# A graph-attention layer and a mixture of experts on one core: another order of work in each slot

## The diff under test

In the attention part, the first layer norm of batch b+2 and the turning of its x are ordered in the middle of batch b, ahead of the row factor's steps or beside them, where before they stood at its end and at the head of the next; the bank plan follows. The nine weight splits stand at the end of batch 0 and at two slots of each of the batches 1 to 4, where before eight stood in the batches 0 and 1. GpSimd scatters a batch in two halves with the adjacency load of batch b+2 between them, and all loads of x are issued at the start. The first layer norm is grouped in five groups instead of four. In the expert part four shared tiles stand first (before: two); shared tiles are loaded three tiles ahead into three buffers (before: two ahead, two buffers); the pairs of the end are loaded in two groups of four behind the tile loads (before: eight at once ahead of them), the store of the last batch and the tails come later, and in the last tiles a third rounding of `hf` per tile is ScalarE's.

```diff
-    order = [("s", 0), ("s", 1)]
-    for i in range(6):
-        order += [("r", 2 * i), ("r", 2 * i + 1), ("s", 2 + i)]
-    order += [("r", i) for i in range(12, TALL)]
+    order = [("s", c) for c in range(4)]
+    for i in range(4):
+        order += [("r", 2 * i), ("r", 2 * i + 1), ("s", 4 + i)]
+    order += [("r", i) for i in range(8, TALL)]
...
-    NXS, NXC, NYS, NM, NYL = 3, 2, 6, 12, 8
+    NXS, NXC, NYS, NM, NYL = 3, 3, 6, 12, 8
...
+    def act_high(k, c):
+        return c % 2 == 1 or (c == 2 and k >= TAIL)
...
-        LN1 = [(0, 1), (1, 2), (2, 5), (5, NB)]
+        LN1 = [(0, 1), (1, 2), (2, 3), (3, 5), (5, NB)]
...
-            for b in range(2, 5):
+            for b in range(2, NB):
                 load_x(b)
             raw_weights(0)
-            weights(0)
-            weights(1)
             row_factor(1)
-            for b in range(5, NB):
-                load_x(b)
-            weights(2)
-            weights(3)
-            weights(4)
...
-            weights(5)
-            row_factor(2)
-            store_x2(0)
-            weights(6)
-            weights(7)
-            weights(8)
-            for b in range(2, NB - 1):
+            raw_weights(1)
+            for b in range(1, NB - 1):
+                if b < 5:
+                    weights(2 * b - 2)
+                elif b == 5:
+                    weights(E)
                 row_factor(b + 1)
                 store_x2(b - 1)
+                if b < 5:
+                    weights(2 * b - 1)
             store_x2(NB - 2)
...
-                if k == 2:
+                if k == 6:
                     store_x2(NB - 1)
-                if k == 6:
+                if k == 11:
                     tails()
...
+                if routed(k + 2):
+                    load_tile(k + 2)
+                if k + 3 < K and not routed(k + 3):
+                    load_tile(k + 3)
                 if k == TAIL + 3:
                     for r in range(NYS):
                         sp.wait_ge(s_ysc[r], 16 * TB * len(range(r, TALL, NYS)))
-                    for c in range(NYL):
-                        load_y(c)
-                if k + 2 < K:
-                    load_tile(k + 2)
+                if TAIL + 3 <= k < TAIL + 5:
+                    for c in range(4):
+                        load_y(4 * (k - TAIL - 3) + c)
...
-            for b in range(NB):
-                if b == 0:
-                    split_low(0)
-                    rstd1(2)
-                    for i in range(1, 4):
-                        split_low(i)
-                if b >= 1:
-                    rstd2(b - 1)
-                if 1 <= b < NB - 1:
-                    load_adj(b + 1)
-                if b == 1:
-                    split_low(4)
-                    rstd1(3)
-                    for i in range(5, 8):
-                        split_low(i)
-                if b == 2:
-                    split_low(8)
+            rstd1(2)
+            rstd1(3)
+            load_adj(2)
+            rstd1(4)
+            for b in range(1, NB):
+                rstd2(b - 1)
+                if 2 * b - 2 <= E:
+                    split_low(2 * b - 2)
                 if b >= 2:
-                    scatter(b - 2, 0, 2 * NT)
-                if b >= 1:
-                    gate_power(b - 1)
+                    gate_power(b - 2)
+                    scatter(b - 2, 0, NT)
+                if 2 * b - 1 <= E:
+                    split_low(2 * b - 1)
+                if b + 2 < NB:
+                    load_adj(b + 2)
+                if b >= 2:
+                    scatter(b - 2, NT, 2 * NT)
...
-                    if jt == 1 and b >= 2:
+                    if jt == 1 and b + 1 < NB:
+                        spread_max(b + 1)
+                    if jt == 2 and b >= 2:
                         ranks(b - 2)
-                    if jt == 2 and b + 1 < NB:
-                        spread_max(b + 1)
-                    if jt == 4 and b + 1 < NB:
+                    if jt == 3 and b + 1 < NB:
                         factor_T(b + 1)
-                    if jt == 4 and b >= 1:
+                    if jt == (3 if b else 6) and b + 2 < NB:
+                        xn_T(b + 2)
+                    if jt == 5 and b >= 1:
                         x2_T(b - 1)
                     if jt == 6 and b >= 1:
                         logits(b - 1)
-                    if jt == 7 and b + 2 < NB:
-                        xn_T(b + 2)
...
-            SPLITS = [(0, 1), (0, 3), (0, 5), (0, 7), (1, 1), (1, 3), (1, 5), (1, 7), (2, 1)]
+            SPLITS = [(0, 7)] + [(b, jt) for b in range(1, 5) for jt in (5, 7)]
...
-                    if jt == 0 and 1 <= b and b + 1 < NB:
-                        xn_copy(b + 1)
                     if n + 2 < NB * NT:
                         over(n + 2)
-                    if jt == 1 and b + 1 < NB:
+                    if jt == 0 and b + 1 < NB:
                         wh_copy(b + 1)
+                    if jt == (1 if b else 4) and b + 2 < NB:
+                        norm1(b + 2, 0)
+                        norm1(b + 2, 1)
+                    if jt == 2 and b + 1 < NB:
+                        factors(b + 1)
                     if jt == 3 and b + 1 < NB:
-                        factors(b + 1)
+                        factor_copy(b + 1)
...
-                    if jt == 4 and b + 1 < NB:
-                        factor_copy(b + 1)
+                    if jt == (4 if b else 7) and b + 2 < NB:
+                        xn_copy(b + 2)
                     if jt == 5 and b >= 1:
                         x2_copy(b - 1)
-                    if jt in (4, 6) and b + 2 < NB:
-                        norm1(b + 2, jt // 2 - 2)
```

More of the change, by code:

```diff
@@ L81, in gnn_moe_layer @@
                 plan(("pr", b + 1, g), 5 + g)
+            plan(("mx", b + 1), 6)
         if b >= 2:
@@ L84, in gnn_moe_layer @@
         if b + 1 < NB:
-            plan(("mx", b + 1), 6)
             plan(("cT", b + 1), 7)
-        if b >= 1:
-            plan(("x2", b - 1, 0), 5)
-            plan(("x2", b - 1, 1), 6)
-            plan(("lg", b - 1), 7)
         if b + 2 < NB:
@@ L93, in gnn_moe_layer @@
             plan(("xn", b + 2, 1), 6)
-    plan(("rk", NB - 2), 7)
+        if b >= 1:
+            plan(("x2", b - 1, 0), 7)
+            plan(("x2", b - 1, 1), 5)
+            plan(("lg", b - 1), 6)
     for k in range(K + 2):
@@ L99, in gnn_moe_layer, with highs @@
             plan(("xT", k + 1), 6)
-        if k == 1:
+        if k == 0:
+            plan(("rk", NB - 2), 7)
+        if k == 3:
             plan(("x2", NB - 1, 0), 6)
             plan(("x2", NB - 1, 1), 7)
-        if k == 2:
+        if k == 4:
             plan(("lg", NB - 1), 7)
-        if k == 3:
+        if k == 5:
             plan(("rk", NB - 1), 7)
+    def act_high(k, c):
+        return c % 2 == 1 or (c == 2 and k >= TAIL)
+    def highs(k, c, by_act):
+        return sum(act_high(m // NC, m % NC) == by_act for m in range(NC * k + c + 1))
     ctx = ExitStack()
@@ L307, in weights @@
             def weights(i):
-                if i + 1 <= E:
+                if 2 <= i + 1 <= E:
                     raw_weights(i + 1)
@@ L335, in _ @@
             row_factor(0)
-            for b in range(2, 5):
+            for b in range(2, NB):
                 load_x(b)
             raw_weights(0)
-            weights(0)
-            weights(1)
             row_factor(1)
-            for b in range(5, NB):
-                load_x(b)
-            weights(2)
-            weights(3)
-            weights(4)
-            sp.wait_ge(*freed("bT"))
+            sp.dma_start(xrows[TRASH:ROWS, :].rearrange("(p k) d -> p k d", k=TB), zrow[:, :, :]).then_inc(s_trash, 16)
             with nc.allow_non_contiguous_dma(reason="the biases once"):
@@ L350, in _ @@
                     sp.dma_start(wsplit[:, :, a, 2 * F:].rearrange("e p w -> p e w"), bw[:, 0:E, a, :]).then_inc(s_bw, 16)
-            sp.wait_ge(s_zero, 1)
-            sp.dma_start(xrows[TRASH:ROWS, :].rearrange("(p k) d -> p k d", k=TB), zrow[:, :, :]).then_inc(s_trash, 16)
-            weights(5)
-            row_factor(2)
-            store_x2(0)
-            weights(6)
-            weights(7)
-            weights(8)
-            for b in range(2, NB - 1):
+            raw_weights(1)
[4 more added lines that the diff above has]
+                    weights(E)
                 row_factor(b + 1)
                 store_x2(b - 1)
+                if b < 5:
+                    weights(2 * b - 1)
             store_x2(NB - 2)
@@ L399, in load_y @@
                 sp.dma_start(yl[:, c % NYL, :, :, :], yrows[2 * c * T:2 * (c + 1) * T, :].rearrange("(p k c) d -> p k c d", k=TB, c=2)).then_inc(s_yl[c % NYL], 16)
-            load_tile(0)
-            load_tile(1)
+            for k in range(3):
+                load_tile(k)
             sp.wait_ge(s_tabA, 1)
@@ L538, in _ @@
             load_adj(1)
-            for b in range(NB):
-                if b == 0:
-                    split_low(0)
```

(89 more changed lines are left out.)

## The program it belongs to

```python
# x (8, 1024, 128), adj (8, 1024, 1024) int32, 8 experts, hidden width 512
h = layernorm(x); Wh = h @ W
e = leaky_relu((Wh @ a1)[:, :, None] + (Wh @ a2)[:, None, :], 0.2)
alpha = softmax(where(adj == 0, -inf, e)); alpha = where(isnan(alpha), 0, alpha)
x = x + alpha @ Wh
h = layernorm(x)
shared = gelu(h @ W1s + b1s) @ W2s + b2s
top 2 of softmax(h @ Wr), weights made to sum to 1 -> mask (zero elsewhere)
private[e] = gelu(h @ W1p[e] + b1p[e]) @ W2p[e] + b2p[e]
out = x + shared + sum over e of mask[e] * private[e]
```

## Where the time went without the edit

| | before |
|---|---|
| time, median of 3 runs (lowest to highest) | 753.52 us (747.12 to 754.6) |
| the profiled execution's own time | 756.6 us |
| its span | 754.8 us |
| TensorE / VectorE / ScalarE / GpSimd busy | 606.5 / 485.0 / 458.2 / 387.6 us |
| mean granted TensorE clock, share of full speed | 0.917 |
| data moved by DMA | 131.29 MB |

### Its profile

How to read it: one execution, slowest core, us unless ns; L and a number is a source line. 1 busy time by engine, 2 the same in 40 slices (tenths; PEclk the granted TensorE clock), 3 DMA queues, 4 the chain that set the end, 5 groups by cost and what they waited for, 6 DMA issues and landing times.

```text
span 754.8 us, 12228 instructions
## 1 busy us (share of the span) xinstructions
PE 606.5 (80%) x3772; PEld 510.5 (68%) x3772; DVE 485.0 (64%) x1178; ACT 458.2 (61%) x780; POOL 387.6 (51%) x400
## 2 busy tenths in 40 slices
PE   3762772969697796948777999999999999999775
PEld 3662672969687696936566777777777777777554
DVE  3351664565647566874685666776777677667887
ACT  3633655656565763544565777786777778777452
POOL 5014442756574755766167533435556555655632
PEclk9886795989898998988999999999999999999887
DMA  7744986837283654342366555547667676741676
GB/s 172 206 102 161 261 171 249 192 101 156 78 207 68 169 105 122 97 166 93 112 213 195 186 179 173 171 155 246 210 222 240 208 224 217 234 154 46 251 224 220
DMA packets 51482, 131.29 MB, mean 174 GB/s; under 512 B 11896, under 2 KB 16682, under 8 KB 49370
## 3 DMA queue, kind: packets, MB, share of 16 engines
q1 hardware_dynamic: 40026, 96.67, 39.9%
q0 software_dynamic: 11392, 33.85, 17.9%
HBM read 110.94 MB, written 38.15 MB: 198 GB/s over the span
## 4 chain that ended last, share of the span: by engine, by line
PE 33%; DVE 19%; DMA 17%; ACT 13%; issue 9%; SPq 4%; POOL 4%; DVEq 0%; ACTq 0%; POOLq 0%
PE bank L643 7%; PE bank L707 5%; PE bank L709 5%; PE bank L708 5%; DMA wst<-wsplit 4%; DVE hl L1237 4%; PE bank L758 4%; PE bank L610 4%; DMA crows<-csb 3%; ACT xn L804 3%; ACT hf L952 3%; DMA crow<-crows 3%; DVE hh L1235 2%; ACT hh L786 2%; DVE adjm L1247 2%
## 5 line engine op out<-in xcount | busy, mean ns | idle before, releaser
L568 POOL DMA_INDIRECT yrows<-adjm,yslot x156 | 158.8, 1018 | 148.4 <-DVE adjm L1247 98.7
L1237 DVE TENSOR_TENSOR hl<-hf,hh 128x512 fp32r<-128x512 f32 x220 | 155.9, 708 | 103.3 <-ACT hh L786 99.5
L643 PE MATMUL bank<-WhA,PT 128*128 128x129 f32 x1024 | 137.9, 291 | 24.4 <-DVE PT L1040 17.3
L952 ACT ACTIVATE hf<-bank,wst 128x512 f32<-128x512 f32 x156 | 107.4, 689 | 77.2 <-PE bank L709 71.5
L525 POOL DMA_INDIRECT xrows<-xn,sslot x128 | 124.9, 976 | 52.5 <-issue 42.2
L1040 DVE SCALAR_TENSOR_TENSOR PT<-R,Bc,bank 128x1024 f32<-128x1024 f32 x64 | 81.6, 1278 | 107.8 <-ACT R L876 82.2
L643 PEld LDWEIGHTS bank<-WhA,PT 128*128 128x128 f32 x1024 | 129.2, 205 | 26.5 <-DVE PT L1040 19.4
L876 ACT ACTIVATE R<-crow,nBc,Dc 128x1024 f32<-128x1024 f32 x64 | 78.2, 1230 | 98.5 <-DVE PT L1040 50.7
L952 ACT ACTIVATE hf<-bank,bw 128x512 f32<-128x512 f32 x64 | 43.8, 685 | 52.9 <-PE bank L709 52.8
L786 ACT ACTIVATE hh<-hf 128x512 fp32r<-128x512 f32 x110 | 69.5, 632 | 3.5
L707 PE MATMUL bank<-hh,wst 128*128 128x512 f32 x156 | 68.0, 436 | 0.0
(11 more groups left out here) (176 smaller groups left out, 1123.7 us busy)
## 6 DMA issues: line engine op xcount, KB each, us to landing
wst<-wsplit SPq DMA_DIRECT2D x78, 514.0 KB, 4.2
adjm<-in_adj_dram POOLq DMA_DIRECT2D x16, 1024.0 KB, 11.8
xs<-xrows SPq DMA_DIRECT2D x39, 264.0 KB, 4.7
wsplit<-wst SPq DMA_DIRECT2D x8, 1024.0 KB, 5.1
adjm<-yrows SPq DMA_DIRECT2D x16, 512.0 KB, 4.9
res<-in_x_dram SPq DMA_DIRECT2D x8, 512.0 KB, 5.8
crow<-crows SPq DMA_DIRECT2D x8, 512.0 KB, 4.6
xcols<-x2T SPq DMA_DIRECT2D x8, 512.0 KB, 5.8
```

The costliest lines, as they stand in the source:

```text
L568: pool.indirect_dma_start(yrows, bass.IndirectOffsetOnAxis(ap=yslot[:, i % NM, t:t + 1], axis=0), ys[:, i % NYS, t, :], None, bounds_check ...
L643: i = pe.matmul(at[t // 3][:, t % 3, :], PT[:, n % 2, t * P:(t + 1) * P], WhA[:, b % 2, jt, :], start=(jt == 0 and t % 3 == 0), stop=(jt = ...
L952: act.activation(hf[:, g % 3, :], hps[g % NC][:, :], ACT.Gelu, bias=bias(k, 0, c)).then_inc(s_hf, 1)
L1237: dve.tensor_tensor(hl[:, c, :], hf[:, g % 3, :], hh[:, c, :].bitcast(F32), ALU.subtract).then_inc(s_hl, 1)
```

## On the chip

The kernel now needs 7.3% less time.

| | before | after |
|---|---|---|
| time, median (lowest to highest) | 752.43 us (747.12 to 754.6) | 696.74 us (694.97 to 698.92) |
| ratio to before, with its 95% interval | | 0.9271 (0.9214 to 0.9328) |
| the profiled execution, its span | 756.6 us, 754.8 us | 694.97 us, 693.1 us |
| TensorE / VectorE / ScalarE / GpSimd busy | 606.5 / 485.0 / 458.2 / 387.6 us | 593.3 / 481.4 / 463.8 / 389.7 us |
| mean granted TensorE clock | 0.917 | 0.959 |

What follows compares the result with a forecast made beforehand. In attention no engine was taken to be full, with TensorE idling behind waits. The terms 27 - 4 + 21 + 8 + 5 = 57 us gave 696 us, put at 702 as some turn into other waits; range 682 to 730 us.

Steps and rivals of the forecast that it cites:

- the first two batches: First two attention batches: with weight splits moved to the batch's end and spread, about 33 us each, 27 us saved.
- The middle batches: Six attention batches: earlier normalizing, turning of x and row factor give back 3.5 us each, 21 us; added splits cost 4.
- The expert part: Expert tiles: four shared tiles first hide a wait, about 8 us; near the end a shared tile's load goes first, 5.
- The strongest way to the other side: Attention: adjacency loads issued later lie bare in six batches, 71 us lost, 767 us; slower by over 1% 0.06.

## Review

### Why the prediction was right, and where its terms were off

The kernel went from 752.43 to 696.74 us; forecast were 702 us, in a range of 682 to 730. The direction and the sum were right, the sum in part by luck: in the traces the first two batches gave 46.0 us instead of 27, all that lies behind them in attention 14.7 instead of 17, and the experts 0.8 instead of 13, so the errors nearly cancel.

**The main cause.** Two parts of the change together made the kernel faster: most of the weight splits left the first two attention batches, and the layer norm and turning of the next batch moved ahead. With the spread of the splits alone the kernel took 727.0 us (24.4 less than the 751.4 of the kernel before beside it); with all of the change but the spread 729.7 us (21.6 less); with both 55.7 us less. That is 9.7 more than the two together, uncertain by some 7 us going by the intervals of the three ratios. With the spread alone the first two batches are short (30.0 and 31.4 us instead of 54.0 and 46.2), but the four behind them get 3 to 5 us longer. Without the spread, the first three batches take 129.4 us together instead of 135.5, and the next three fall from 100.6 to 80.5 us.

**The first two batches** were to give 27 us. They gave 46.0 us. The term was too small because the only wait named was ScalarE's for the first weight load. It was put at 17.50 us, which is the length of the load on the chain; ScalarE itself idled 8.98 us for it. The same splits held the kernel in two more places: the row factor of the next batch stood in SyncE's queue behind the store of split weights, 11.3 us in batch 0 and 11.5 us in batch 1, and further weight loads were waited for as the first was (6.44 and 9.45 us when the row factor no longer stood). When the row factor's two transfers alone were issued ahead of those stores, the kernel took 740.0 us instead of 751.4: 11.4 us, half of the 22.8 us that they had stood, because the other waits then ended last. What of the rest is the weight loads' and what the later layer norm's (8.49 us of waiting for its factors in that run) was not taken apart. The stretches that the prediction read, 44.6 and 48.9 us, were also cut elsewhere than at the batch's own start; cut from one projection to the next they were 54.0 and 46.2 us. Of the 46.0 us, 6.8 are TensorE's shorter busy time, at a granted clock of 0.94 to 0.99 instead of 0.75 to 0.80, a term that the sum did not have.

**The middle batches** were to give 3.5 us each in six batches, 21 us, less 4 for the splits added to three of them: 17 us. They gave 14.7 us, 8.4 in four batches and 6.3 in the last two. The mechanism was right: before, TensorE waited in a batch 2.5 to 3.7 us for the normalized x and 2.3 to 2.9 us for the turned x, and these waits are gone. But both terms were too small. With all of the change but the spread of the splits, three such batches took 26.4 to 27.3 us instead of 33.1 to 34.0, 6.7 us each: 4.3 us less idle time, and 2.4 us less busy time at a granted clock of 1.00 instead of 0.90. The splits took most of that back: 31.7 to 32.5 us in the same three batches of the changed kernel, 15.4 us for the three, where 4 us were given for all. The trace shows what holds them there: GpSimd makes a power for the gates right behind a split's subtraction, and TensorE waits 2.60 to 3.21 us a batch behind it, against 0.5 us at most where no split stands; the rest is mostly longer busy time. Taking the subtractions off GpSimd did not give it back: with them on VectorE the kernel took 720.8 us, and 713.5 us with a later adjacency load, both slower than the changed kernel's 696.7; in both traces ScalarE met new waits of 12 to 17 us for weights, and the price of GpSimd's queue alone stays open.

**The expert part** was to give 8 us at its start, where four shared tiles were to hide the wait for the first routed rows, and 5 at its end. The end gave 6.9 us between tiles 49 and 55; the new place of the pair loads and ScalarE's third rounding changed there together and were not taken apart. The start gave nothing. The step that failed is the reading of TensorE's idle 11.2 us between 360 and 400 us as that wait. It stood there 3.0 us for the last batch's routing, 3.2 us behind a table that VectorE makes and 2.8 us behind the tails; for the first routed rows it waited only 2.5 us, at 339.5 us. With four shared tiles first, the routing and the table come two tiles later with the same 3.0 and 3.2 us, so a lead of 7.7 us at the third tile is gone at the fifth. The eight tail stores cost in both kernels: the next tile's load, behind them in SyncE's queue, was waited for 3.56 us before and 4.75 us after. At the twelfth tile, with all of this paid, the changed kernel is 5.7 us behind, of which the later tails explain about 1; the rest was not taken apart. Together the expert part gave 0.8 us in the traces, and changed alone it took the kernel to 753.4 us, 0.5% more than the one beside it.

**The strongest way to the other side**, adjacency loads lying bare for 71 us, did not come: TensorE idled 0.0 us ahead of all 512 turnings of the mask, although a load now takes 13.2 us in the median instead of 11.8. The adjacency load's place seems to matter for another transfer, though no run changed it alone: with the subtractions on VectorE and both loads issued at 144.5 us, ScalarE waited 16.94 us for weights, and 1.82 us where the adjacency load came 4.7 us behind them.

### What to carry to other kernels

A queue that issues transfers in program order belongs to the step that is needed soonest: look for the time between the moment when a transfer's source is ready and its issue, for a transfer that ends last. Work that can be done at any time (here the split of weights) can be spread thin, but its price is the wait that it adds in the stage it moves to (here GpSimd's queue ahead of the gates), so price it with the other changes in place. A wait removed at the start of a stage is won only if the first item of the steady rhythm comes earlier too, so count it there. An idle stretch is no price for one wait: list what ends the idle time in it before giving it to a cause.

### What the runs showed of the hardware that was not expected

- A load of two halves of 256 KB, issued at 144.0 and 144.5 us together with an adjacency load (two of 1,024 KB as they land) from another queue, let ScalarE start 19.3 us after its issue; with the adjacency load 4.7 us later it was 4.2 us. The traces of the kernel after and of the two kernels with the subtractions on VectorE agree: for the four such loads with an adjacency load issued up to 2.8 us ahead of the second half or up to 0.7 us behind it, ScalarE started 14.3 to 19.3 us after its issue; for the eight with the adjacency load 1.05 us or more behind, 3.8 to 5.5 us. No run changed the order of these two loads alone. The Trainium skill's page "DMA: Bandwidth & Descriptors", section on queues, rings and completion order, says that each DMA engine takes turns between the queues it has work for, a packet at a time. That agrees with a load being slowed by another queue's, but no run here shows how the packets took turns, or what the size of the weights' pieces had to do with it.
- The granted clock gave part of the gain back as shorter matmuls: in three batches without splits, with waits of 1.3 us at most, TensorE was granted full speed (1.00, the level of 2.4 GHz throughout) and was busy 25.1 to 25.5 us; in the same batches of the kernel before, with two waits of 2.3 to 3.7 us around the head of each, the mean was 0.90 to 0.91 and it was busy 27.5 to 28.1 us for the same matmuls.
- Eight small stores, each with a register load for its address, took 8.4 us of SyncE's queue, 1.05 us each (8.78 us in the kernel before).
